# Quantised activations turned by TensorE as bf16 in the last stage of an attention and feed-forward kernel

**Profile.** One profiled execution on the slowest core, in us unless ns is written; L12 is line 12 of the kernel. 1 busy time (PEld: TensorE's weight loads), 2 busy tenths in 40 slices (PEclk: granted clock), 3 DMA queues, 4 the chain that ended last, 5 costly groups with the idle time before them and its releaser, 6 DMA issues. The chain is left out here.

```text
span 784.6 us, 24255 instructions
## 1 busy us (share of the span) xinstructions
PE 639.8 (82%) x8444; PEld 533.8 (68%) x8474; DVE 614.2 (78%) x1918; ACT 509.2 (65%) x1130; POOL 483.5 (62%) x629
## 2 busy tenths in 40 slices
PE   0578976977878532899887999999999999999974
PEld 0457765766766411789766788888888888888863
DVE  6398999999999761586546778878887888788884
ACT  0589977878868200445424677787778777877774
POOL 2444456656657563344467877877787778776650
PEclk9999999999989755999989999999999999999996
DMA  5580001111110011455410000011001100110000
GB/s 158 151 299 24 22 29 32 42 35 35 38 32 20 23 40 34 117 144 141 132 38 20 22 26 23 22 30 29 23 23 29 29 23 23 28 30 16 13 8 17
DMA packets 52238, 39.66 MB, mean 51 GB/s; under 512 B 7192, under 2 KB 48792, under 8 KB 51736
## 3 DMA queue, kind: packets, MB, share of 16 engines
q1 hardware_dynamic: 35216, 24.07, 10.5%
q0 software_dynamic: 4096, 8.40, 3.7%
q10 hardware_dynamic: 12808, 5.65, 2.5%
HBM read 25.38 MB, written 12.71 MB: 49 GB/s over the span
## 5 line engine op out<-in xcount | busy, mean ns | idle before, releaser
L477 POOL TENSOR_TENSOR p_pr<-p_pr,p_rc 128x512 f32<-128x512 f32 x64 | 67.9, 1062 | 74.0 <-DVE p_rc L598 72.7
L432 ACT ACTIVATE p_qm<-ps_q,p_bqm,cst 128x128 f32<-128x128 f32 x256 | 92.9, 468 | 0.8
L484 POOL DMA_INDIRECT slots_in<-p_x,idx_all x64 | 64.1, 1001 | 31.8 <-DVE idx_all L584 16.9
L1131 PEld LDWEIGHTS p_w<-l_wo,p_oT 128*128 128x128 f32 x512 | 61.3, 195 | 26.4 <-issue 24.9
L1226 POOL DMA_INDIRECT p_gy<-slots_out,idx_all x64 | 66.7, 1042 | 19.9 <-issue 15.2
L1252 POOL TENSOR_TENSOR p_vd<-p_vd,l_bv 128x1024 f32<-128x1024 f32 x32 | 75.6, 2363 | 0.0
L1046 PE MATMUL p_r<-p_cT,l_wk 128*128 128x128 f32 x512 | 71.8, 285 | 2.5 <-PEq L734 2.5
L311 PE MATMUL ps_s<-p_kb,p_qm 128*128 128x128 f32 x512 | 72.3, 302 | 0.0
L1046 PEld LDWEIGHTS p_r<-p_cT,l_wk 128*128 128x128 f32 x512 | 65.6, 200 | 6.6 <-issue 3.4
L311 PEld LDWEIGHTS ps_s<-p_kb,p_qm 128*128 128x128 f32 x512 | 70.1, 220 | 0.0
L1131 PE MATMUL p_w<-l_wo,p_oT 128*128 128x128 f32 x512 | 65.7, 282 | 4.0 <-DVE p_y L1365 3.4
(11 more groups left out here) (203 smaller groups left out, 1817.7 us busy)
## 6 DMA issues: line engine op xcount, KB each, us to landing
p_xe<-slots_in SPq DMA_DIRECT2D x80, 64.0 KB, 2.1
slots_out<-p_ye ACTq DMA_DIRECT2D x80, 64.0 KB, 2.1
p_cT<-in_ctx_twice SPq DMA_DIRECT2D x32, 128.0 KB, 2.1
x_all<-in_x SPq DMA_DIRECT2D x8, 256.0 KB, 7.0
p_cT<-in_ctx_turned SPq DMA_DIRECT2D x32, 64.0 KB, 1.9
out_x<-p_y SPq DMA_DIRECT2D x32, 64.0 KB, 1.5
slots_in<-p_zeros SPq DMA_DIRECT2D x1, 1024.0 KB, 5.1
gu<-in_L_ffn_gate_w SPq DMA_DIRECT2D x1, 1024.0 KB, 6.6
```

What stands on the lines that cost most here:

```text
L432: last = act.activation(qm[p][:, :, j, :], ps_q[:, 0, :].rearrange("p (b s) -> p b s", b=2), ACT.Identity, bias=bqm[:, j:j + 1], scale=mas ...
L477: g.tensor_tensor(probs, probs, rc[p][:, 8 * b:8 * b + 8].unsqueeze(2).broadcast_to([P, 8, S]), ALU.mult).then_inc(pr_done, 1)
L484: g.indirect_dma_start(xbuf, bass.IndirectOffsetOnAxis(ap=idx_all[:, t, k:k + 1], axis=0), x2[:, t, :], None, bounds_check=ZERO - 1, oob_i ...
L1131: last = pe.matmul(ps_w[:, 0:D], oT[p][:, c, :, :], wo[:, c, :], start=(c == 0), stop=(c == HP - 1))
```

**Starting point.**

| | before |
|---|---|
| time, median of 3 (us) | 782.51 (782.03 to 782.9) |
| profiled execution, time (us) | 786.52 |
| its span (us) | 784.6 |
| PE busy | 639.8 us, 82% |
| DVE busy | 614.2 us, 78% |
| ACT busy | 509.2 us, 65% |
| POOL busy | 483.5 us, 62% |

**Computes.**

```python
def _quant_act(x):
    scale = 127.0 / jnp.clip(jnp.max(jnp.abs(x), axis=-1, keepdims=True), EPS, None)
    xq = jnp.clip(jnp.round(x * scale), -128.0, 127.0) / scale
    ...
def _bitlinear(x, w):
    return jnp.einsum('bsi,oi->bso', _quant_act(x), _quant_weight(w))
h = jax.nn.gelu(_bitlinear(x, w1), approximate=False)   # 128 -> 512
return _bitlinear(h, w2)                                # 512 -> 128
...
x = x + _L1_xattn_ref(_layernorm(x, axis=-1), ctx_1024, ctx_1024, ...)
x = x + _L1_ffn_ref(_layernorm(x, axis=-1), L1_ffn_w1, L1_ffn_w2)
```

**Patch.** VectorE takes the constant off itself in a further pass, which writes the integers as bf16. TensorE turns them as bf16 against a bf16 identity, which VectorE makes at the start of the stage, into bf16 views of the same accumulator memory. ScalarE copies the turned tiles without a constant. The float32 tiles with the constant lose their second buffer, and the bf16 ones get two. The further pass of the hidden activations stands after the second half of the key copies and the second mix; that of the input stands after the attention's normalisation.

```diff
+        ps_xi, ps_hi = ps_x[:, P:P + P // 2].bitcast(BF16), ps_r[:, 1, 0:FF // 2].bitcast(BF16)
...
+            pe.wait_ge(idb_done, 1)
...
-                    pe.transpose(ps_x[:, P:2 * P], xf[p][:, :], ident).then_inc(xi_mm, 1)
+                    pe.transpose(ps_xi, xi[p][:, :], idb[:, :]).then_inc(xi_mm, 1)
...
-                        last = pe.transpose(ps_r[:, 1, P * c:P * c + P], hf[p][:, P * c:P * c + P], ident)
+                        last = pe.transpose(ps_hi[:, P * c:P * c + P], hi[p][:, c, :], idb[:, :])
...
-                    act.activation(xiT[p][:, :], ps_x[:, P:2 * P], ACT.Copy, bias=-MAGIC).then_inc(xiT_done, 1)
+                    act.activation(xiT[p][:, :], ps_xi, ACT.Copy).then_inc(xiT_done, 1)
...
-                    act.activation(hiT[p][:, :, :], ps_r[:, 1, :].rearrange("p (c n) -> p c n", c=FC), ACT.Copy, bias=-MAGIC).then_inc(hiT_done, 1)
+                    act.activation(hiT[p][:, :, :], ps_hi.rearrange("p (c n) -> p c n", c=FC), ACT.Copy).then_inc(hiT_done, 1)
...
+            v.tensor_copy(idb[:, :], ident).then_inc(idb_done, 1)
...
                 if ts.has(HI):
                     t, p = ts.at(HI)
                     steps.passed(qs2_got)
-                    ge(v, hi_mm, t - 1)
-                    v.tensor_scalar(hf[p][:, :], hid[p][:, :], qs2[p][:, :], MAGIC, ALU.mult, ALU.add).then_inc(hi_done, 1)
+                    hf_got = steps.mark(v.tensor_scalar(hf[:, :], hid[p][:, :], qs2[p][:, :], MAGIC, ALU.mult, ALU.add))
                 if ts.has(1) and ts.at(1)[0] >= 2:
                     keys(ts.at(1)[0], 1)
                 if ts.has(3):
                     steps.passed(mix_0)
                     mix(1).then_inc(mixed, 1)
+                if ts.has(HI):
+                    t, p = ts.at(HI)
+                    steps.passed(hf_got)
+                    ge(v, hi_mm, t - 1)
+                    v.tensor_scalar(hi[p][:, :, :], hf[:, :], -MAGIC, None, ALU.add).then_inc(hi_done, 1)
...
                 if ts.has(XI):
                     t, p = ts.at(XI)
                     steps.passed(qs_got)
-                    ge(v, xi_mm, t - 1)
-                    v.tensor_scalar(xf[p][:, :], xln4[:, :], qs[p][:, :], MAGIC, ALU.mult, ALU.add).then_inc(xi_done, 1)
+                    xf_got = steps.mark(v.tensor_scalar(xf[:, :], xln4[:, :], qs[p][:, :], MAGIC, ALU.mult, ALU.add))
                 if ts.has(3):
                     t, p = ts.at(3)
                     v.wait_ge(rs_done, t + 1)
...
+                if ts.has(XI):
+                    t, p = ts.at(XI)
+                    steps.passed(xf_got)
+                    ge(v, xi_mm, t - 1)
+                    v.tensor_scalar(xi[p][:, :], xf[:, :], -MAGIC, None, ALU.add).then_inc(xi_done, 1)
```

More of the change, by code:

```diff
@@ L996, in phase3 @@
         xln4 = sb("p4_xln", [P, D])
-        xf = [sb(f"p4_xf{i}", [P, D]) for i in range(2)]
+        xf, idb = sb("p4_xf", [P, D]), sb("p4_idb", [P, P], BF16)
+        xi = [sb(f"p4_xi{i}", [P, D], BF16) for i in range(2)]
         xiT = [sb(f"p4_xiT{i}", [P, D], BF16) for i in range(2)]
-        hid, hf = ([sb(f"p4_{n}{i}", [P, FF]) for i in range(2)] for n in ("h", "hf"))
+        hid, hf = [sb(f"p4_h{i}", [P, FF]) for i in range(2)], sb("p4_hf", [P, FF])
+        hi = [sb(f"p4_hi{i}", [P, FC, P], BF16) for i in range(2)]
         hiT = [sb(f"p4_hiT{i}", [P, FC, P], BF16) for i in range(2)]
@@ L1018, in phase3 @@
         st = [sem(f"out_st{i}") for i in range(2)]
-        v_step, g_step = sem("v_step3"), sem("g_step3")
+        v_step, g_step, idb_done = sem("v_step3"), sem("g_step3"), sem("idb_done")
         block = ctx.enter_context(nc.Block())
@@ L1263, in _ @@
         def _(v):
+            v.tensor_copy(idb[:, :], ident).then_inc(idb_done, 1)
             steps = Steps(v, v_step)
             def turn(ts):
-                steps.turn(ts, NT, {"max": (0, 2), "am2": (HI, 3), "xi": (XI, 4), "mix": (3, 2), "sum": (0, 1), "st4": (-1, 1)})
+                steps.turn(ts, NT, {"max": (0, 2), "am2": (HI, 4), "xi": (XI, 5), "mix": (3, 2), "sum": (0, 1), "st4": (-1, 1)})
                 def mix(k):
```

**Effect.** About level: a run takes 0.48% more time than it did.

The changed kernel takes 790.37 us (median of 22 runs, 787.02 to 793.47). Beside it the kernel before takes 786.46 us in 22 runs (782.03 to 791.24); the 782.51 us shown ahead are three of these. The ratio is 1.0048 with a 95% interval from 1.003 to 1.0067: the change makes the kernel about 3.9 us slower. The profiled execution took 791.69 us, its span is 789.8 us.

The account below looks back on a forecast made before the run. TensorE was taken to bound the last stage's steady turns: about 27 turns at 0.28 us give 7.6 us, drain cancelling, identity costing 0.2 us; with some GpSimd loss, 6 us gained, 776.5 us, range 773.5 to 784 us.

Parts of the forecast that it names:

- What TensorE would save: Steady turn, TensorE: bf16 transposes give back 0.22 us for the hidden activations and 0.055 us for the input, about 0.28 us.
- That each nanosecond off TensorE's stream counts: Steady turn of 11.2 us: TensorE bounds it with hardly a gap, so savings count unless another engine takes over.
- Who would take part of the gain: Steady turn: the wide VectorE pass moves GpSimd's products by about 0.4 us, leaving some 0.3 us; part of the gain lost.
- That the drain cancels: Drain of the last stage: the added pass and the quicker transposes cancel, so no net change.
- The identity: Start of the last stage: making the new bf16 identity costs some 0.2 us.
- The strongest way to slower: Steady turns: input pass meets GpSimd's long product, about 1.5 us beyond VectorE's slack in 27 turns, 822 us; slower 0.18.

**Why the prediction was wrong.**

The main cause of the measured outcome: in the steady turns nothing is gained, since the added 512-wide pass stands ahead of the output tile for which TensorE waits, and costs the 0.27 us a turn that the quicker transposes give. The drain becomes about 2.7 us longer, since there the added pass lies on the chain and TensorE's clock is low for the last output projection. With the change in the last tiles alone the kernel was slower by a factor of 1.0044 (1.0014 to 1.0075); the whole change gives 1.0048 (1.003 to 1.0067).

The forecast of 776.5 us was 6 us below 782.51 us, the median of three runs. Over 22 runs the kernel before takes 786.46 us, so 3.95 of the 13.9 us between the forecast and the measured 790.37 us are not the change. The rest is a gain of 6 us that became a loss of 3.9 us. In the two profiles, whose spans differ by 5.2 us, the steady turns give a loss of 0.7 us where 7.6 us of gain were forecast, the drain 2.65 us, the fill of the pipeline 1.5 us and the time ahead of the last stage's first transpose 0.3 us.

- **What TensorE would save** was forecast as 0.28 us a turn. The transposes gave 0.22 us for the hidden activations; the input's step gave 0.10 us, of which the query product behind it took back 0.05 us. This was right: with ScalarE's work shortened as well and the new pass out of the way, the turn fell by 0.28 us. The Trainium skill, "TensorE: Matmul & The Clock Gate", section "Wait — 56ns, not 53.3ns?", gives 55.6 ns from start to start for back-to-back products of 128 columns at the full clock; the trace agrees with 0.22 us for four.
- **That each nanosecond off TensorE's stream counts** is the step that failed. TensorE was busy for over 39 of 40 us, and the chain held only TensorE pieces, but that does not say how far behind the next loop is. Two loops were within about 0.03 us of the turn. The first runs through VectorE's output pass, which ended 0.15 us before TensorE's output projection started, and that is what the hand-over takes: TensorE already waited there, by about 0.2 us a turn (1.97 us from the start of the value products to that of the projection, against 1.78 us with the output pass moved up). TensorE's transposes lie in this loop, so a saving on them counts, but so does a pass ahead of the output pass, which the prediction priced for GpSimd alone. With a 512-wide pass put there and nothing else changed, the turn went from 11.19 to 11.46 us. In the changed kernel it takes back what the transposes give (11.22 us). The second is ScalarE's unbroken row from the attention's output to the Gelu, which frees the accumulator for the next query product; the transposes that became quicker are not in it. With the 512-wide pass moved behind the output pass the turn still was 11.17 us. With two table loads and the Gelu taken out of that row as well, the turn fell to 10.91 us.
- **Who would take part of the gain** was forecast as GpSimd, with 0.3 us to spare. GpSimd was served later, but its product ended 0.67 us before TensorE took it up; from 470 to 730 us TensorE never waited for it. The wait that mattered was in the chain of the kernel before: 0.03 us ahead of the output projection, which is followed by the transposes.
- **That the drain cancels** was wrong by 2.65 us, the largest term of the measured loss. It holds only behind the last output projection, where the kernel took 0.5 us less. Ahead of it, VectorE's passes run one after another into GpSimd's products and back to TensorE, and the added pass stands in that chain with 0.42 to 0.43 us in each of three laps: 1.5 us more. With the pass alone added, it was 1.2 us more. And the last output projection took 3.75 instead of 2.02 us at half the granted clock. This second part does not need the 512-wide pass: with the change made for the input alone, the projection took 3.75 us too.
- **The identity** was priced at 0.2 us and cost nothing: from the start of VectorE's last copy in the stage before to the first transpose in this one it is 12.9 us in both kernels.
- **The strongest way to slower**, the input's pass held up by GpSimd's long product in each turn, did not happen: the pass took 218 to 223 ns in 23 steady turns, as it starts directly behind the pass that releases GpSimd. In the drain, where that order is missing, the scaling pass took 2.18 us beside GpSimd's product before and 2.19 us after. The Trainium skill, "SBUF — State Buffer", section "SBUF: two separate sides", says that VectorE, in a two-port mode or with two inputs from the on-chip memory, and GpSimd share a pair of ports as an exclusive lock, and the one that starts second waits for the whole instruction of the other; the trace agrees, with 2.19 us for a pass that takes 0.28 us alone.

What stays open: the fill of the pipeline took 38.4 to 40.8 us in the eight profiles, 1.5 us more in the changed kernel's than in that of the kernel before. TensorE's granted clock from 422 to 428 us was 0.62 there and 0.91 before, ahead of any tile that the change touches, so this is not put down to the change. What a turn would take with no wait for the output pass and none for the Gelu was not run. Nor is it shown what keeps the clock down at the last output projection. It was down (3.49 to 3.78 us) in all six kernels that turn the last tiles' input in bf16, and full (2.02 us) in both that turn it in float32, with one profile of each. One tile earlier the same projection was slow in all eight (2.92 to 3.78 us), in the kernel before too (3.40 us at a granted clock of 0.56). Keeping TensorE busy there was not tried.

**What to carry to other kernels.**

Before time is taken from the busiest engine of a software pipeline, look at each of its semaphore waits in one turn and note by how much the awaited instruction came early: where that is no more than a hand-over (0.14 to 0.15 us here), the engine already waits, whatever its busy share. Follow each such wait back round its loop. A saving counts only as far as the shortened work lies in every loop that is as long as the turn, and work added in such a loop is paid for. Put added work behind the instruction that another engine waits for, not ahead of it. Price the fill and the drain as chains of their own: a pass that hides in a steady turn can cost its whole length there.

**What was not expected of the hardware.**

In the drain the clock of TensorE cost as much as the added work (1.7 and 1.5 us). The same output projection took 2.02 us at a granted clock of 1.00 and 3.75 us at 0.50, and the four float32 transposes 0.60 and 1.11 us. Taking both table loads and the Gelu out of each of ScalarE's turns made the steady turns 6.9 us shorter in sum than with the 512-wide pass behind the output pass alone, but not the drain, which took 54.0 us against 53.0, with both of its last projections at half clock.
